# Dense experts in blocks of four rows of every expert, with the combine weights spread once

## The chip, the cores and the metric

The kernel runs on one core of one Trainium2 chip. The metric is the device time of one execution in microseconds; three runs of the kernel before lie between 1003.51 and 1005.74 us, with a median of 1005.56. The names of the engines are those of the profile: PE is TensorE (PEld its weight loads), DVE is VectorE, ACT is ScalarE, POOL is GpSimd, SP is SyncE, whose queue issues most of the DMAs.

## The reference

The program is a chain of four layers on x (8 sequences of 128 tokens, 256 channels): a WKV recurrence, an attention layer with 8 experts, a quantised cross attention, and a second experts layer. The change lies in the last one alone:

```python
logits = x @ gate_weight.T                       # 1024 tokens, 32 experts
probs = softmax(logits)
topv, topi = top_k(probs, 8)
topv = topv / clip(topv.sum(-1), 1e-12)
scaled = topv * layer_alpha
active = scaled >= 0.05                          # TAU
fallback = arange(8) == argmax(scaled)           # where no one is active
active = active | empty & fallback
routing_weights = topv * active
routing_weights = routing_weights / clip(routing_weights.sum(-1), 1e-12)
combine[token, topi] += routing_weights          # 1024 x 32
for w_gu, w_d, c_e in experts:                   # 32 experts, 96 hidden rows each
    g, u = split(x @ w_gu.T)
    out += (silu(g) * u) @ w_d.T * c_e[:, None]
```

Here x is the layer-normed input of the layer; the sum is added to the input. Every expert is computed for every token; the combine weight is zero where an expert isn't chosen.

## The kernel before

`experts1_stage` (from L1635) runs on five engines with an instruction stream of each written out by hand and semaphores between them. The 32 x 96 = 3072 hidden rows are 24 blocks of 128 (`BLOCKS`). For each block, in two halves of 512 tokens, TensorE makes the gate rows (`gates`, 6 products of 128 x 512) and the up rows (`ups`, 6 more), ACT takes silu of the gate rows, DVE multiplies them with the up rows (`e_gated`, L1975). Products are made of a high and a low part in fp32r (`products`, L91 to L93): high by high, high by low, low by high. So the weights are rounded on ACT (`round_w`, L1730) and the remainder is taken on POOL (`split_w`, by `low`, L84), and the hidden rows are rounded on DVE (`e_h_hi`, L1982) and split on POOL (`e_h_lo`, L84).

The combine weight enters between: a hidden row belongs to an expert, so each block needs its experts' weights in its 128 rows, for 512 tokens. TensorE makes these with one product per half (L1834) of a 0/1 matrix, loaded with the block's weights, by `cT`, the weights with experts on the rows (high and low, 64 rows). DVE multiplies them in (`e_hid`, L1979), reading them from PSUM. The downward half (`down`) is 12 products of 128 x 256 into the four accumulators `e_acc`.

Order: the eight halves of the first four blocks (`AHEAD`) run gates and ups first, into SBUF copies made by ACT, while DVE works the routing out (L1912 to L84 of `combine`) on the eight chosen values of a token, then spreads them to 32 experts. The weights are then turned (L1784), the eight early halves get their spreading product and their downward half, and a loop over groups of four blocks runs for the other 20: upward half, spreading product, downward half of the half block before. Weights stand in four buffers of rounded parts and two of raw ones (`pack`), which one DMA a block fills.

Of the kernel before, what the change touches and what calls it, by code (L numbers as in the profile page):

```python
# [19 lines left out]
fp32 = mybir.dt.float32  # L20
bf16 = mybir.dt.bfloat16
f32r = mybir.dt.float32r
u32 = mybir.dt.uint32
# [1608 lines left out]
AHEAD = 4  # L1632


def experts1_stage(nc, k, io):  # L1635
    with Memory(nc) as m:
# [3 lines left out]
        iota = m.sb("e_iota", [P, E1])  # L1640
        alpha = m.sb("alpha", [P, 1])
        probs = m.sb("e_probs", [P, B, E1])
        row = {n: m.sb("e_row_" + n, [P, B]) for n in ("max", "sum", "inv", "topsum", "topinv", "best", "idle", "first", "wsum", "winv")}
        top, top_i, top_f = m.sb("e_top", [P, B, K1]), m.sb("e_top_i", [P, B, K1], u32), m.sb("e_top_f", [P, B, K1])
        scaled, active, is_best = m.sb("scaled", [P, B, K1]), m.sb("active", [P, B, K1]), m.sb("is_best", [P, B, K1])
        where, fallback = m.sb("where", [P, B, K1]), m.sb("fallback", [P, B, K1])
        weight = m.sb("weight", [P, B, K1])
        spread = m.sb("spread", [P, B, E1, K1])
        combine = m.sb("combine", [P, B, E1])
        combine2 = m.sb("combine2", [P, B, 2, E1], f32r)  # L1650
        cT = m.sb("cT", [2 * E1, T], f32r)
        yT_hi, yT_lo = m.sb("e_yT_hi", [P, CB, T], f32r), m.sb("e_yT_lo", [P, CB, T], f32r)

        pack = [m.sb(f"pack{i}", [P, PACK + P]) for i in range(2)]
        w_hi = [m.sb(f"e_w_hi{i}", [P, PACK + P], f32r) for i in range(AHEAD)]
        w_lo = [m.sb(f"e_w_lo{i}", [P, PACK], f32r) for i in range(AHEAD)]
        early = [m.sb(f"e_early{i}", [P, 512]) for i in range(2 * AHEAD)]
        early_up = [m.sb(f"e_early_up{i}", [P, 512]) for i in range(2 * AHEAD)]
        silu = [m.sb(f"e_silu{i}", [P, 512]) for i in range(2)]
        gated = [m.sb(f"e_gated{i}", [P, 512]) for i in range(2)]  # L1660
# [4 lines left out]
        acc = [m.ps(f"e_acc{i}", [P, 2, C]) for i in range(4)]  # L1665

        s = lambda name: m.sem("e_" + name)
        consts_in, gate_in = s("consts_in"), s("gate_in")
        rstd_step, y_done = s("rstd"), s("y")
        turned, yT_out, logits_made, route, exp_done = s("turned"), s("yT_out"), s("logits"), s("route"), s("exp")  # L1670
        yT_split, c_split, c_turned, cT_out = s("yT_split"), s("c_split"), s("c_turned"), s("cT_out")
        w_in = [s(f"w_in{i}") for i in range(2)]
        w_hi_done, w_lo_done = s("w_hi"), s("w_lo")
        gates_made, ups_made, c_made, up_out = s("gates_made"), s("ups_made"), s("c_made"), s("up_out")
# [3 lines left out]
        def blocks(eng, step, last_apart=False):  # L1678

            for r in range(AHEAD):  # L1680
                step(r, r)
            with eng.Fori(1, BLOCKS // AHEAD - last_apart) as i:
                for r in range(AHEAD):
                    step(AHEAD * i + r, r)
            if last_apart:
                for r in range(AHEAD):
                    step(BLOCKS - AHEAD + r, r)

        def is_early(blk):
            return isinstance(blk, int) and blk < AHEAD  # L1690

        def bank(blk, par, h, what):


            n = 2 * (blk if is_early(blk) else AHEAD + par) + h
            if not is_early(blk):
                return ring[(3 * n + what) % 4]
            return ring[n % 4] if what == 2 else ring[(2 * n + what) % 4]

        def next_split(blk, par, do):  # L1700

            if isinstance(blk, int) and not AHEAD <= blk + AHEAD - 1 < BLOCKS:
                return
            do(blk + AHEAD - 1, (par - 1) % AHEAD)

        with nc.Block() as block:  # L1706

            @block.sync
            def _(sp):
                sp.dma_start(gate_w[:, :, :], io["gate_w1"].rearrange("(cb p) e -> p cb e", p=P)).then_inc(gate_in, 16)  # L1710
                sp.dma_start(iota[:, :], io["iota"]).then_inc(consts_in, 16)
                sp.dma_start(alpha[:, :], io["alpha"]).then_inc(consts_in, 16)

                def load(blk, par):
                    par %= 2
                    wait_past(sp, w_lo_done, blk - 1)
                    sp.dma_start(pack[par][:, :], io["pack"][bass.ds(blk, 1), :, :].rearrange("o p n -> (o p) n")).then_inc(w_in[par], 16)

                blocks(sp, load)
                for j in range(4):  # L1720
                    sp.wait_ge(x_done, j + 1)
                    sp.dma_start(io["out"][2 * j:2 * j + 2].rearrange("b s c -> s b c"), k.x1[:, 2 * j:2 * j + 2, :]).then_inc(out_done, 16)
                sp.wait_ge(out_done, 64)

            @block.scalar
            def _(act):
                def round_w(blk, par):
                    act.wait_ge(w_in[par % 2], 16 * earlier(blk, par % 2) + 16)
                    wait_past(act, added, 2 * (blk - AHEAD + 1))
                    act.activation(w_hi[par][:, :], pack[par % 2][:, :], ACT.Copy).then_inc(w_hi_done, 1)  # L1730

                round_w(0, 0)
                for h in range(2):
                    for c in range(CB):
                        n = CB * h + c
                        act.wait_ge(turned, n + 1)
                        act.activation(yT[:, c, 512 * h:512 * (h + 1)], ring[n][:, :], ACT.Copy).then_inc(yT_out, 1)
                for r in range(1, AHEAD):
                    round_w(r, r)
                act.wait_ge(route, 2)  # L1740
                act.activation(probs[:, :, :], probs[:, :, :], ACT.Exp).then_inc(exp_done, 1)
                for n in range(2 * AHEAD):
                    act.wait_ge(gates_made, n + 1)
                    act.activation(early[n][:, :], bank(n // 2, n // 2, n % 2, 0)[:, :], ACT.Silu).then_inc(silu_done, 1)
                    act.wait_ge(ups_made, n + 1)
                    act.activation(early_up[n][:, :], bank(n // 2, n // 2, n % 2, 1)[:, :], ACT.Copy).then_inc(up_out, 1)

                act.wait_ge(c_turned, 2)
                for h in range(2):
                    act.activation(cT[:, 512 * h:512 * (h + 1)], acc[h][0:2 * E1, :, :].rearrange("p r c -> p (r c)"), ACT.Copy)\  # L1750
                        .then_inc(cT_out, 1)

                def work(blk, par):
                    for h in range(2):
                        n = 2 * blk + h
                        if not is_early(blk):
                            act.wait_ge(gates_made, n + 1)
                            wait_past(act, gated_done, n - 1)
                            act.activation(silu[h][:, :], bank(blk, par, h, 0)[:, :], ACT.Silu).then_inc(silu_done, 1)  # L1759
                    next_split(blk, par, round_w)  # L1760
# [337 lines left out]
```

## Time and profile before

| what | value |
| --- | --- |
| median of the runs | 1005.56 us |
| span of the profiled execution, first to last instruction | 1001.8 us |
| last experts layer, from its first weights' DMA to the end | about 735 to 1001.8 us |
| PE busy in the span | 819.9 us (82%) |
| DVE, ACT, POOL busy | 656.8, 437.0, 488.6 us |
| mean granted TensorE clock | 0.902 |
| median time to landing of a block's weights (448 KB) | 3.3 us |

The time of a run is longer than the span, since it holds what lies around the first and the last instruction; the profiled execution's own time is not listed beside its span. A matmul's shown duration is longer than the spacing to the next, since matmuls are pipelined: read spacings from the start times. "L93 <- e_yT_hi, e_w_lo" are names without buffer numbers. The granted clock is a share of 2.4 GHz: 0.50 is 1.2 GHz.

### The profile page before, as it was taken

To read this page: it belongs to the slowest core of one execution; us is meant where nothing else is said; L and a number is where in the kernel's file an instruction comes from. 1 tells how busy PE (TensorE), PEld (TensorE's weight loads), DVE (VectorE), ACT (ScalarE), POOL (GpSimd) and SP (SyncE) were. 2 spreads that over 40 slices of the span, in tenths; PEclk is the share of its full clock that TensorE was granted. 3 is DMA by queue.
4 is the path that set the end of the run, shared out by engine and by line. 5 is a ranking of instruction groups with operands and counts; after the bars stand their busy time and mean duration, and the time that the engine had idled before them with its cause. 6 is when DMAs were issued, how large, how long until landed. Compare 5 with 4: busy or idle time off the path is not lost. (4 is left out here: it accounts for less than half of the span.)

```text
span 1001.8 us, 16829 instructions
## 1 busy us (share of the span) xinstructions
PE 819.9 (82%) x5227; PEld 710.8 (71%) x5243; DVE 656.8 (66%) x1256; ACT 437.0 (44%) x1101; POOL 488.6 (49%) x399
## 2 busy tenths in 40 slices
PE   4315899999996169999999970599759799999996
PEld 3114788888885069999999970377557677777775
DVE  7985565665653459999999966678757633433333
ACT  4643555555561135655555541588625122212210
POOL 3744743433433556556556538545260744444442
PEclk9757999999996579999999995699859899999999
DMA  4014000000005447777777713000021111111101
GB/s 175 0 24 141 1 2 1 0 0 0 0 1 189 178 138 205 219 207 210 217 205 215 211 48 110 1 1 0 2 64 49 37 56 37 55 44 48 55 0 42
DMA packets 40454, 79.82 MB, mean 80 GB/s; under 512 B 5984, under 2 KB 20448, under 8 KB 40416
## 3 DMA queue, kind: packets, MB, share of 16 engines
q1 hardware_dynamic: 33968, 70.57, 23.6%
q10 hardware_dynamic: 4912, 4.59, 1.3%
q0 software_dynamic: 1536, 4.20, 1.3%
q8 instruction: 18, 0.29, 0.1%
q14 instruction: 20, 0.16, 0.0%
HBM read 68.33 MB, written 11.01 MB: 79 GB/s over the span
## 5 line engine op out<-in xcount | busy, mean ns | idle before, releaser
L84 POOL TENSOR_TENSOR c_w_lo<-c_w,c_w_hi 128x512 fp32r<-128x512 f32 x105 | 140.0, 1334 | 97.2 <-ACT c_w_hi L959 96.0
L84 POOL TENSOR_TENSOR e_h_lo<-e_hid,e_h_hi 128x512 fp32r<-128x512 f32 x48 | 64.8, 1349 | 137.1 <-DVE e_h_hi L1982 137.1
L91 PE MATMUL gu_ps<-xT_hi,c_w_hi 128*128 128x256 f32 x420 | 121.1, 288 | 1.4 <-DVE xT_lo L84 1.4
L92 PE MATMUL gu_ps<-xT_lo,c_w_hi 128*128 128x256 f32 x420 | 119.7, 285 | 0.0
L93 PE MATMUL gu_ps<-xT_hi,c_w_lo 128*128 128x256 f32 x420 | 119.7, 285 | 0.0
L1975 DVE TENSOR_TENSOR e_gated<-e_ring,e_silu 128x512 f32<-128x512 f32 x40 | 27.7, 691 | 115.3 <-PE e_ring L93 115.3
L84 DVE TENSOR_TENSOR c_w_lo<-c_w,c_w_hi 128x256 fp32r<-128x256 f32 x105 | 99.9, 952 | 3.2 <-ACT c_w_hi L959 3.2
L959 ACT ACTIVATE c_w_hi<-c_w 128x768 fp32r<-128x768 f32 x105 | 88.0, 840 | 9.1 <-ACT ys L968 9.1
L1759 ACT ACTIVATE e_silu<-e_ring 128x512 f32<-128x512 f32 x40 | 24.0, 599 | 154.9 <-PE e_ring L93 154.9
L690 POOL TENSOR_TENSOR probs_n<-probs,rinv 128x512 f32<-128x512 f32 x32 | 33.3, 1041 | 107.1 <-DVE rinv L758 107.1
L91 PEld LDWEIGHTS gu_ps<-xT_hi,c_w_hi 128*128 128x128 f32 x420 | 81.6, 194 | 1.8 <-DVE xT_lo L84 1.8
L92 PEld LDWEIGHTS gu_ps<-xT_lo,c_w_hi 128*128 128x128 f32 x420 | 81.6, 194 | 0.0
L93 PEld LDWEIGHTS gu_ps<-xT_hi,c_w_lo 128*128 128x128 f32 x420 | 81.5, 194 | 0.0
L979 ACT ACTIVATE silu<-gu_ps 128x256 f32<-128x256 f32 x105 | 40.1, 382 | 94.8 <-PE gu_ps L93 94.8
L91 PE MATMUL e_ring<-e_yT_hi,e_w_hi 128*128 128x512 f32 x192 | 76.7, 399 | 0.0
L92 PE MATMUL e_ring<-e_yT_lo,e_w_hi 128*128 128x512 f32 x192 | 76.4, 398 | 0.0
L93 PE MATMUL e_ring<-e_yT_hi,e_w_lo 128*128 128x512 f32 x192 | 75.8, 395 | 0.0
L91 PE MATMUL e_acc<-e_w_hi,e_h_hi 128*128 128x256 f32 x192 | 60.0, 313 | 7.3 <-POOL e_h_lo L84 7.3
L84 DVE TENSOR_TENSOR c_h_lo<-hid,c_h_hi 128x256 fp32r<-128x256 f32 x105 | 57.4, 547 | 3.6
L91 PE MATMUL ey_ps<-c_w_hi,c_h_hi 128*128 128x256 f32 x210 | 59.5, 283 | 0.3 <-DVE c_h_lo L84 0.3
L92 PE MATMUL ey_ps<-c_w_lo,c_h_hi 128*128 128x256 f32 x210 | 59.4, 283 | 0.0
L93 PE MATMUL ey_ps<-c_w_hi,c_h_lo 128*128 128x256 f32 x210 | 59.4, 283 | 0.0
(311 smaller groups left out, 2466.0 us busy)
## 6 DMA issues: line engine op xcount, KB each, us to landing
c_w<-in_pack SPq DMA_DIRECT2D x105, 384.0 KB, 3.5
pack<-in_pack SPq DMA_DIRECT2D x24, 448.0 KB, 3.3
x_slots<-zeros SPq DMA_DIRECT2D x4, 960.0 KB, 7.8
xs<-x_slots SPq DMA_DIRECT2D x15, 256.0 KB, 3.4
y_slots<-ys ACTq DMA_DIRECT2D x15, 256.0 KB, 3.5
w_stage<-in_wo SPq DMA_DIRECT2D x4, 512.0 KB, 5.3
x<-in_x SPq DMA_DIRECT2D x2, 512.0 KB, 4.9
a_stage<-in_wq SPq DMA_DIRECT2D x2, 512.0 KB, 8.5
```

The lines of the kernel that those rows point to most:

```text
L84: return eng.tensor_tensor(out, x, high.bitcast(fp32), ALU.subtract)
L91: pe.matmul(out, sh, mh, start=first, stop=False, skip_group_check=True)
L92: pe.matmul(out, sh, ml, start=False, stop=False, skip_group_check=True)
L93: return pe.matmul(out, sl, mh, start=False, stop=last, skip_group_check=True)
L690: pool.tensor_tensor(pn[g % 2][:, :, :], probs[g % 2][:, :, :], rinv[:, G0 * g:G0 * (g + 1)].unsqueeze(2).to_broadcast([P, G0, P]), ALU.mu ...
L959: act.activation(w_hi[f][:, :], w[f][:, :], ACT.Copy).then_inc(w_hi_done, 1)
L979: act.activation(silu[i][:, :], gu_ps[f % RING][:, 0, :], ACT.Silu).then_inc(silu_done, 1)
L1759: act.activation(silu[h][:, :], bank(blk, par, h, 0)[:, :], ACT.Silu).then_inc(silu_done, 1)
L1975: dve.tensor_tensor(gated[h][:, :], up_of[:, :], silu_of[:, :], ALU.mult).then_inc(gated_done, 1)
```

## The change

The blocks are cut differently: block b holds rows 4b to 4b + 3 of each of the 32 experts. So every block has the same expert in the same row, and one 128 x 1024 tile (`share`) with the combine weights, each expert's four times, serves all blocks. It is made once: DVE writes `combine` four times over, eight products with the identity turn it, ACT copies it to SBUF. DVE multiplies it in from SBUF (`hide`). The product L1834 goes, the 0/1 matrix too.

The downward half of block b runs behind the upward half of block b + 2 (`BEHIND`) throughout. Two blocks' upward halves run before the routing ends, not four, with no SBUF copies of them; `gate` on DVE is put between the routing's steps for the first halves. Upward and downward weights come by DMAs of their own (256 and 128 KB), two buffers each, rounded and split apart.

The routing works on all 32 columns: the eight largest are found, replaced in a copy by -1, and the mask is what was replaced; the first largest for the fallback likewise. The division by the softmax's sum goes, since it cancels. The high part of the tokens comes from PSUM on ACT, the low part from PSUM on DVE, without POOL. The logits' first half starts after two of the four copies of the turned tokens.

```diff
-AHEAD = 4
+ROWS = P // E1
+BEHIND = 2
...
+                    if upward(blk + BEHIND):
+                        silus(blk + BEHIND, par, 0)
+                    if upward(blk + 1):
+                        round_down(blk + 1, 1 - par)
+                    if upward(blk + BEHIND):
+                        silus(blk + BEHIND, par, 1)
+                    if upward(blk + BEHIND + 1):
+                        round_up(blk + BEHIND + 1, 1 - par)
+
+                blocks(work)
+                with act.Fori(1, BLOCKS // 2 - 2) as i:
+                    for r in range(2):
+                        work(2 * i + r, r)
+                for blk in range(BLOCKS - 4, BLOCKS):
+                    work(blk, blk % 2)
...
-                    pe.matmul(bank(blk, par, h, 2)[:, :], w_hi[par][0:2 * E1, PACK:PACK + P], cT[:, 512 * h:512 * (h + 1)],
-                              start=True, stop=True).then_inc(c_made, 1)
...
+                        pe.wait_ge(up_lo_done, blk + 1)
+                    wait_past(pe, silu_done, n - 1)
+                    multiply(ring[2 * h][:, :], par, h, 0).then_inc(gates_made, 1)
+                    wait_past(pe, gated_done, n - 1)
+                    multiply(ring[2 * h + 1][:, :], par, h, 1).then_inc(ups_made, 1)
...
-                with pe.Fori(1, BLOCKS // AHEAD) as i:
-                    for r in range(AHEAD):
-                        up(AHEAD * i + r, r, 0)
-                        down(AHEAD * i + r - 1, (r - 1) % AHEAD, 1, False, False)
-                        up(AHEAD * i + r, r, 1)
-                        down(AHEAD * i + r, r, 0, False, False)
-                down(BLOCKS - 1, AHEAD - 1, 1, False, True)
+                pe.wait_ge(combined, 1)
+                for b in range(B):
+                    t = pe.matmul(acc[b // HB][:, b % HB // 2, P * (b % 2):P * (b % 2 + 1)],
+                                  combine[:, b, :, :].rearrange("p e r -> p (e r)"), k.ident[:, :],
+                                  start=True, stop=True)
+                    if b % HB == HB - 1:
+                        t.then_inc(share_made, 1)
+
+                def work(blk, par):
+                    first, last = isinstance(blk, int) and blk == 0, isinstance(blk, int) and blk == BLOCKS - 1
+                    for h in range(2):
+                        if upward(blk + BEHIND):
+                            up(blk + BEHIND, par, h)
+                        down(blk, par, h, first, last)
+
+                blocks(work)
+                rest(pe, work)
...
-                    for h in range(2):
-                        n = 2 * blk + h
-                        pool.wait_ge(hi_done, n + 1)
-                        low(pool, h_lo[h][:, :], hid[h][:, :], h_hi[h][:, :]).then_inc(lo_done, 1)
-                    next_split(blk, par, split_w)
-
-                blocks(pool, work, last_apart=True)
+                    split_h(blk, 0)
+                    if upward(blk + 1):
+                        split_down(blk + 1, 1 - par)
+                    split_h(blk, 1)
+                    if upward(blk + BEHIND + 1):
+                        split_up(blk + BEHIND + 1, 1 - par)
...
+                def gate(blk, par, h):
+                    n = 2 * blk + h
+                    dve.wait_ge(silu_done, n + 1)
+                    dve.wait_ge(ups_made, n + 1)
+                    dve.tensor_tensor(gated[2 * par + h][:, :], ring[2 * h + 1][:, :], silu[h][:, :], ALU.mult).then_inc(gated_done, 1)
...
+                dve.tensor_tensor(combine[:, :, :, :], weight[:, :, :].unsqueeze(3).to_broadcast([P, B, E1, ROWS]),
+                                  row["winv"][:, :].unsqueeze(2).unsqueeze(3).to_broadcast([P, B, E1, ROWS]), ALU.mult).then_inc(combined, 1)
+                gate(1, 1, 0)
+                gate(1, 1, 1)
...
+                def hide(blk, par, h):
+                    n = 2 * blk + h
+                    if isinstance(blk, int) and blk == 0:
+                        dve.wait_ge(share_out, h + 1)
+                    dve.wait_ge(gated_done, n + 1)
+                    wait_past(dve, lo_done, n - 1)
+                    dve.tensor_tensor(hid[h][:, :], gated[2 * par + h][:, :], share[:, 512 * h:512 * (h + 1)], ALU.mult).then_inc(hid_done, 1)
+                    dve.wait_ge(hid_done, n + 1)
+                    wait_past(dve, added, n - 1)
+                    dve.tensor_copy(h_hi[h][:, :], hid[h][:, :]).then_inc(hi_done, 1)
 
                 def work(blk, par):
                     for h in range(2):
-                        n = 2 * blk + h
-                        dve.wait_ge(silu_done, n + 1)
-                        if is_early(blk):
-                            dve.wait_ge(up_out, n + 1)
-                            up_of, silu_of = early_up[n], early[n]
-                        else:
-                            dve.wait_ge(ups_made, n + 1)
-                            up_of, silu_of = bank(blk, par, h, 1), silu[h]
-                        dve.tensor_tensor(gated[h][:, :], up_of[:, :], silu_of[:, :], ALU.mult).then_inc(gated_done, 1)
-                        dve.wait_ge(c_made, n + 1)
-                        dve.wait_ge(gated_done, n + 1)
-                        wait_past(dve, lo_done, n - 1)
-                        dve.tensor_tensor(hid[h][:, :], bank(blk, par, h, 2)[:, :], gated[h][:, :], ALU.mult).then_inc(hid_done, 1)
-                        dve.wait_ge(hid_done, n + 1)
-                        wait_past(dve, added, n - 1)
-                        dve.tensor_copy(h_hi[h][:, :], hid[h][:, :]).then_inc(hi_done, 1)
-
-                blocks(dve, work)
-                dve.wait_ge(added, 2 * BLOCKS)
+                        hide(blk, par, h)
+                        if upward(blk + BEHIND):
+                            gate(blk + BEHIND, par, h)
+
+                blocks(work)
+                rest(dve, work)
...
-    gate = gate_up[:, :I1].reshape(BLOCKS, P, CB, P).transpose(0, 3, 2, 1).reshape(BLOCKS, P, CB * P)
-    up = gate_up[:, I1:].reshape(BLOCKS, P, CB, P).transpose(0, 3, 2, 1).reshape(BLOCKS, P, CB * P)
-    down = down.transpose(0, 2, 1).reshape(BLOCKS, P, C)
-    expert = np.arange(BLOCKS * P).reshape(BLOCKS, 1, P) // I1
-    one = (expert == np.arange(P)[None, :, None] % E1).astype(np.float32)
-    return dict(pack=np.concatenate([gate, up, down, one], 2))
+    blocked = lambda w: w.reshape(E1, BLOCKS, ROWS, -1).transpose(1, 0, 2, 3).reshape(BLOCKS, P, -1)
+    columns = lambda w: blocked(w).reshape(BLOCKS, P, CB, P).transpose(0, 3, 2, 1).reshape(BLOCKS, P, CB * P)
+    return dict(up=np.concatenate([columns(gate_up[:, :I1]), columns(gate_up[:, I1:])], 2),
+                down=blocked(down.transpose(0, 2, 1)))
```

On TensorE, in the loop, where an upward half meets a downward half. Before (`e_ring` is PSUM for the upward products, `e_acc` the accumulators, `e_w` a block's weights):

```order
L91 MATMUL e_ring<-e_yT_hi,e_w_hi 128x512
L92 MATMUL e_ring<-e_yT_lo,e_w_hi 128x512
L93 MATMUL e_ring<-e_yT_hi,e_w_lo 128x512
L1834 MATMUL e_ring<-cT,e_w_hi 128x512
L1840 REGISTER_ALU
L91 MATMUL e_acc<-e_w_hi,e_h_hi 128x256
L92 MATMUL e_acc<-e_w_lo,e_h_hi 128x256
```

Now:

```order
L91 MATMUL e_ring<-e_yT_hi,up_hi 128x512
L92 MATMUL e_ring<-e_yT_lo,up_hi 128x512
L93 MATMUL e_ring<-e_yT_hi,up_lo 128x512
L1811 ISA
L1813 REGISTER_ALU
L91 MATMUL e_acc<-down_hi,e_h_hi 128x256
L92 MATMUL e_acc<-down_lo,e_h_hi 128x256
```

The spreading product is gone from between them; the downward half is that of two blocks before.

On DVE, at the head of the loop. Before:

```order
L1975 TENSOR_TENSOR e_gated<-e_ring,e_silu 128x512
L79 REGISTER_ALU
L1979 TENSOR_TENSOR e_hid<-e_ring,e_gated 128x512
L1982 CAST e_h_hi<-e_hid 128x512
L1968 REGISTER_ALU
```

Now:

```order
L79 REGISTER_ALU
L1961 TENSOR_TENSOR e_hid<-e_gated,share 128x512
L1964 CAST e_h_hi<-e_hid 128x512
L1897 ISA
L1899 TENSOR_TENSOR e_gated<-e_ring,e_silu 128x512
```

The hidden multiply of block b now stands ahead of the gating of block b + 2, and both its inputs are SBUF tiles.

On POOL, in the loop. Before:

```order
L84 TENSOR_TENSOR e_h_lo<-e_hid,e_h_hi 128x512
L1882 REGISTER_ALU
L84 TENSOR_TENSOR e_h_lo<-e_hid,e_h_hi 128x512
L1870 REGISTER_ALU
L84 TENSOR_TENSOR e_w_lo<-pack,e_w_hi 128x768
```

Now:

```order
L84 TENSOR_TENSOR e_h_lo<-e_hid,e_h_hi 128x512
L1858 REGISTER_ALU
L84 TENSOR_TENSOR down_lo<-down_in,down_hi 128x256
L1862 REGISTER_ALU
L84 TENSOR_TENSOR e_h_lo<-e_hid,e_h_hi 128x512
L1854 REGISTER_ALU
L84 TENSOR_TENSOR up_lo<-up_in,up_hi 128x512
```

The weights' split is in two parts, and the upward part, of block b + 3, is the last thing in a block, behind both splits of hidden rows.

## Rows read from the trace of the kernel before

**Rows 1.** Busy time by stretch: us, then each engine's, PEclk, DMA share, GB/s.

```profile
798.00:992.00 194.00, 194.00 (x1008) 153.20 (x1006) 72.24 (x120) 38.22 (x57) 83.48 (x58) 0.99 0.12 38
```

**Rows 2.** Timeline of PE in one half block: start us, us, instruction [idle before].

```profile
848.23 0.40 PE L91 MATMUL e_ring<-e_yT_hi,e_w_hi 128*128 128x512 f32 x1
...
850.75 0.39 PE L93 MATMUL e_ring<-e_yT_hi,e_w_lo 128*128 128x512 f32 x1
851.07 0.50 PE L1834 MATMUL e_ring<-cT,e_w_hi 64*128 64x512 f32 x1
851.50 0.38 PE L91 MATMUL e_acc<-e_w_hi,e_h_hi 128*128 128x256 f32 x1
851.72 0.28 PE L92 MATMUL e_acc<-e_w_lo,e_h_hi 128*128 128x256 f32 x1
...
853.03 0.40 PE L91 MATMUL e_ring<-e_yT_hi,e_w_hi 128*128 128x512 f32 x1
```

**Rows 3.** Timeline of ACT, DVE and POOL in the next half.

```profile
854.61 0.60 ACT L1759 ACTIVATE e_silu<-e_ring 128x512 f32<-128x512 f32 x1 [4.12 <-PE e_ring L93]
855.11 0.94 ACT L1730 ACTIVATE e_w_hi<-pack 128x896 fp32r<-128x896 f32 x1
856.04 0.69 DVE L1975 TENSOR_TENSOR e_gated<-e_ring,e_silu 128x512 f32<-128x512 f32 x1 [2.76 <-PE e_ring L93]
856.82 0.69 DVE L1979 TENSOR_TENSOR e_hid<-e_ring,e_gated 128x512 f32<-128x512 f32 x1
857.55 0.43 DVE L1982 CAST e_h_hi<-e_hid 128x512 fp32r<-128x512 f32 x1
858.06 1.29 POOL L84 TENSOR_TENSOR e_h_lo<-e_hid,e_h_hi 128x512 fp32r<-128x512 f32 x1 [3.40 <-DVE e_h_hi L1982]
```

**Rows 4.** Timeline of PE in the first experts layer, upward to downward products.

```profile
500.02 0.28 PE L93 MATMUL gu_ps<-xT_hi,c_w_lo 128*128 128x256 f32 x1
500.14 0.28 PE L91 MATMUL ey_ps<-c_w_hi,c_h_hi 128*128 128x256 f32 x1
```

**Rows 5.** One tile's instructions (e_gated): ns minimum/median/maximum, first and last start.

```profile
L1975 DVE TENSOR_TENSOR e_gated<-e_early_up,e_early x8: 677/684/2328, 772.0 to 793.7; 128x512 f32<-128x512 f32 x8
```

**Rows 6.** The same for c_w_lo, the weights' remainder in the first experts layer.

```profile
L84 DVE TENSOR_TENSOR c_w_lo<-c_w,c_w_hi x105: 409/1159/1331, 340.6 to 589.7; 128x256 fp32r<-128x256 f32 x105
L84 POOL TENSOR_TENSOR c_w_lo<-c_w,c_w_hi x105: 1258/1303/1575, 353.4 to 589.1; 128x512 fp32r<-128x512 f32 x105
```

**Rows 7.** Timeline of PE and ACT at the start of the layer.

```profile
743.28 7.01 PE L1776 MATMUL e_acc<-e_gate_w,e_yT 128*128 128x32 f32 x32 [0.78 <-ACT e_yT L1737]
...
750.10 0.77 PE L91 MATMUL e_ring<-e_yT_hi,e_w_hi 128*128 128x512 f32 x1
...
753.52 0.40 ACT L1741 ACTIVATE e_probs<-e_probs 128x256 f32<-128x256 f32 x1
...
773.80 1.03 PE L1784 MATMUL e_acc<-ident,combine 128*64 128x128 f32 x8
```

**Rows 8.** Groups of DVE's routing: count, busy us, mean ns, idle before.

```profile
L1926 DVE FIND_INDEX8 e_top_i<-e_top,e_probs 128x8 uint32<-128x32 f32 x8 | 1.3, 187 | 0.0
L1923 DVE MAX8 e_top<-e_probs 128x8 f32<-128x32 f32 x8 | 0.8, 178 | 0.0
L1914 DVE TENSOR_TENSOR e_probs<-e_acc,e_row_max 128x256 f32<-128x256 f32 x1 | 0.4, 424 | 0.0
L1947 DVE TENSOR_REDUCE e_row_wsum<-weight 128x8 f32<-128x64 f32 x1 | 0.2, 221 | 0.0
```

**Rows 9.** Busy time by stretch, columns as in rows 1, after a pause.

```profile
798.35:803.00 4.65, 4.65 (x17) 3.66 (x15) 0.00 (x0) 0.60 (x1) 2.20 (x2) 0.63 0.25 81
```

**Rows 10.** Timeline: two of PE's pauses, and the additions of the output.

```profile
797.18 0.39 PE L91 MATMUL e_acc<-e_w_hi,e_h_hi 128*128 128x256 f32 x1 [1.96 <-POOL e_h_lo L84]
...
993.59 0.39 PE L91 MATMUL e_acc<-e_w_hi,e_h_hi 128*128 128x256 f32 x1 [1.40 <-POOL e_h_lo L84]
...
995.32 2.48 DVE L1987 TENSOR_TENSOR x<-x,e_acc 128x512 f32<-128x512 f32 x4 [3.13 <-PE e_acc L93]
```

More of the change, by code:

```diff
@@ L1654, in experts1_stage @@
[L1654 to L1658, printed above, removed]
+        row = {n: m.sb("e_row_" + n, [P, B]) for n in ("max", "topsum", "topinv", "any", "idle", "wsum", "winv")}
+        top, best = m.sb("e_top", [P, B, K1]), m.sb("e_best", [P, B, K1])
@@ L1681, in blocks @@
                 step(r, r)
[L1682 to L1704, printed above, removed]
+        def rest(eng, step):
+            with eng.Fori(1, BLOCKS // 2 - 1) as i:
+                for r in range(2):
+                    step(2 * i + r, r)
+            for r in range(2):
+                step(BLOCKS - 2 + r, r)
+        def upward(blk):
+            return not isinstance(blk, int) or blk < BLOCKS
@@ L1726, in _ @@
             def _(act):
[L1727 to L1732, printed above, removed]
-                for h in range(2):
[L1734 to L1746, printed above, removed]
@@ L1762, in _, with round_up, round_down @@
-                blocks(act, work, last_apart=True)
+                def round_up(blk, par):
+                    act.wait_ge(up_w_in[par], 16 * earlier(blk, par) + 16)
+                    wait_past(act, ups_made, 2 * (blk - 1))
+                    act.activation(up_hi[par][:, :], up_in[par][:, :], ACT.Copy).then_inc(up_hi_done, 1)
+                def round_down(blk, par):
+                    act.wait_ge(down_w_in[par], 16 * earlier(blk, par) + 16)
+                    wait_past(act, added, 2 * (blk - 1))
+                    act.activation(down_hi[par][:, :], down_in[par][:, :], ACT.Copy).then_inc(down_hi_done, 1)
@@ new lines, in silus @@
+                def silus(blk, par, h):
+                    n = 2 * blk + h
+                    act.wait_ge(gates_made, n + 1)
+                    wait_past(act, gated_done, n - 1)
+                    act.activation(silu[h][:, :], ring[2 * h][:, :], ACT.Silu).then_inc(silu_done, 1)
+                round_up(0, 0)
+                for n in range(2 * CB):
+                    act.wait_ge(turned, n + 1)
+                    act.activation(yT[:, n % CB, 512 * (n // CB):512 * (n // CB + 1)], ring[n][:, :], ACT.Copy).then_inc(yT_out, 1)
@@ new lines, in _ @@
+                split_up(2, 0)
+                def work(blk, par):
+                    split_h(blk, 0)
[5 more added lines that the diff above has]
+                blocks(work)
+                with pool.Fori(1, BLOCKS // 2 - 2) as i:
+                    for r in range(2):
+                        work(2 * i + r, r)
```

251 lines of the change are left out of this document (111 added, 140 removed).

## The prediction

> **What bounds the kernel now.** I read busy time by stretch first. From 798 to 992 us, the loop over the experts of the second layer, TensorE is busy 194.00 of 194.00 us at a granted clock of 0.99; DVE is busy 72, ACT 38, POOL 83 [rows 1]. So there time is what TensorE's queue holds, as long as nothing makes it wait, and the timeline of one half block (512 tokens) shows what it holds [rows 2]. The half starts at 848.23 and the next at 853.03: 4.80 us. The 12 upward products (gate and up) run from 848.23 until 850.98 (the last starts at 850.75 and takes one spacing of 0.23): 2.75 us. Then 0.09 us pass, the one product that spreads the combine weights (64 rows instead of 128) starts at 851.07, and the first downward product starts 0.43 us later, its successor 0.22 after that. The 12 downward products end 1.53 us after their first start. In the first experts layer, where a downward product follows an upward one directly, the start follows 0.12 us later, with no pause [rows 4].
>
> **The loop, per half.** Removed: the spreading product. By its columns alone it is one spacing, 0.23 us. By rows 2 it is 0.09 + 0.43, and the downward 12 then should take 12 x 0.12 = 1.43 instead of 1.53: 0.62 us. I take 0.62, since rows 4 show a change between two products of 128 rows without any loss; the lower end is 0.23. The Trainium skill, "TensorEngine Tiling (Array Packing)", Key Properties, says that a change of tiling mode, not of the tile alone, drains the engine; this product is the only one of 64 rows in the loop, and the pauses on both sides of it agree. By that rule the sum is the 0.62; without it, the 0.23.
> So a half is 2.75 + 1.43 = 4.18 us and a block 8.36 (before 9.59), if two chains keep up.
>
> Chain one, weights. Block b+3's upward weights are rounded on ACT behind the silu of block b+2's second half and split on POOL. Let T be the end of that half's gate products. In rows 2 and 3 the half of 853.03 ends its gates at 854.40, silu starts at 854.61 (T + 0.21), the next ACT instruction 0.50 later (T + 0.71); 512 columns cost about what silu takes, 0.60: T + 1.31. POOL follows about 0.08 later (the cast ends at 857.98, POOL starts at 858.06), and 1.29 us for 512 columns is T + 2.68; with 0.08 for the way to TensorE T + 2.76. TensorE has 1.37 us of up products and 1.43 of downward ones until it needs them: T + 2.80. It just fits: cost 0. If POOL takes 1.575, the maximum of 105 such splits in the first experts layer [rows 6], it is late by 0.25 per block, 5 us in 22 blocks.
>
> Chain two, hidden rows. DVE now multiplies two SBUF tiles (gated and share), where before it read PSUM. Let U be the end of the up products. The gating multiply starts at U + 0.26 (855.78 to 856.04) and ends at U + 0.95; alone the hidden multiply would end at U + 1.66. But POOL is at the split above until T + 2.68, which is U + 1.31. Such a multiply takes 0.68 us alone and 2.33 behind POOL in the early blocks of before [rows 5], and in the first experts layer a subtraction of this kind takes 0.41 at least and 1.16 at the median, while POOL's stays at 1.26 to 1.58 [rows 6]. So I let DVE wait until U + 1.31: hidden multiply to U + 2.0, cast (0.04 + 0.43) to 2.47, POOL 0.08 + 1.29 to 3.84, to TensorE 3.92. TensorE comes to this downward half after 1.43 + 2.75, at U + 4.18. It is hidden by 0.26; the other half of the block meets no split there. Cost 0 by these rows, since two blocks of delay are what covers it.
> The Trainium skill, "SBUF — State Buffer", Who interferes with whom, speaks against this edit: a DVE instruction with two inputs in SBUF contends with a GpSimd instruction that reads SBUF, and the later one is blocked until the first is done. The trace agrees, 2.33 us against 0.68. By the rule the wait is there in each block, and the sum changes only if it outgrows the 0.26.
>
> The weights' DMAs become two a block, each freed a block ahead by POOL; SP's queue holds the two kinds in the order in which POOL frees them. Each is freed about one block, 8.36 us, before ACT rounds it; I cost them at nothing, and without that cover a late load would stand in chain one at its full delay.
>
> **The start.** TensorE may start the logits after two of four ACT copies of the turned tokens: 2 x 0.55 = 1.1 us earlier than 743.28; the rest of the way moves with it, so the first upward product is at 749.0 instead of 750.10 [rows 7]. Before, eight halves go ahead of the routing and end at 773.80: 23.7 us, of which 96 x 0.229 = 22.0 are products at full clock and 1.7 the half clock at the start. Now four halves go ahead: 11.0 + 1.7, until 761.7. Routing on DVE starts with the logits, at 749.0: two instructions of 256 columns (0.46 each with the wait) and the exponential (0.40, plus 0.1) until 750.4. Then 8 maxima and 16 match instructions at 0.11 and 0.16 us (the match replacement is not in the trace; finding indices is the nearest, 0.19 long and overlapped), 3.4 us; eight of 256 columns at 0.46, 3.7; eight small at 0.23, 1.8; two gatings 1.5; the spread of 1024 columns, 1.2 by twice 0.69 less its overhead [rows 3, 8]. That is 11.6, plus 1.0 for waits on POOL's splits: 763.0. The nearest bounds are 11 and the 18 us that it takes before from the exponential (753.52) to the turn of the weights. So TensorE waits 1.3 us. Eight products then spread the weights: 1.03 us by the eight turns of before, 3.5 by the 16 logit products in 7.01 [rows 7]; I take 2.5. The loop starts at 765.5.
>
> **The loop and the end.** 22 blocks of 8.36 are 183.9; for the clock after the wait I add 1.7, the loss in 798.35 to 803.00, where 4.65 us ran at 0.63 [rows 9]: 951.1. The last upward half ended 1.43 before, at 949.7. The last two blocks have only downward halves. The first of them waits for gating, hidden multiply, cast and split (0.95 + 0.71 + 0.47 + 1.37 + 0.08 = 3.6 us; TensorE waited 1.40 at this place before [rows 10]); each of the other three follows 1.43 (TensorE's bound) to 2.5 us (hidden multiply, cast and split one after another) later, and I take 2.5, as all three use SBUF; the last products take 1.5. 949.7 + 3.6 + 7.5 + 1.5 = 962.3. Before, the output takes from 995.32 to 1001.8, 6.5 us; two of its four additions (2.48 us together) now run before TensorE ends: 5.3. The span becomes 967.6, 34.2 less than 1001.8. Runs shown have a median of 1005.56, 3.8 above the profiled span; with the same 3.8 around it: **971 us**. As a check: 48 spreading products at 0.62 are 29.8 of the 34.2; the rest is the shorter waits around the routing.
>
> **Rivals.**
> *A chain is late in each block.* Its slack is 0.04 and 0.26 us. For it: DVE's wait on POOL (rows 5, 6) and a loop with weights only two deep. Against it: POOL's 4.6 us and DVE's 3.6 us fit in a block of 8.36. With POOL at 1.575 for splits it is 5 us, with 0.65 a block (both of DVE's SBUF instructions waiting) 14: 976 to 985.
> *Only the columns are saved.* If the pauses of rows 2 come from the change between upward and downward work and not from the 64 rows, 48 x 0.39 = 19 us stay: 990. Rows 4 speak against it.
> *Routing is no shorter.* At 18 us it ends at 768.4 instead of 763.0, and the clock falls again: + 7: 978.
> *Slower.* A pause in each block, with the clock behind it. Place: the upward products of each block, behind the weights' split. Before, the pause of 1.96 us that ended at 797.18 was followed by the stretch at 0.63 that lost 1.7 us [rows 9, 10]. If a chain is late by 1.4 us a block, and each pause is followed by such a loss, a block costs 3.1 more and 22 blocks 68: 1039. It decides from 1.6 us a block in all. Against it: neither chain reaches more than 0.65.
> *The change doesn't remove the product*: excluded, no product of 64 rows is left in TensorE's order.
>
> **How the numbers follow.** Forecast 0.62; late chain 0.20; columns only 0.06; routing 0.07; slower 0.05. The bounds of the loop's start (2 earlier to 7 later) and of the tail (3 earlier) give 962 to 982 for the first; with most of the late chain and the routing, and the columns at its edge, 962 to 990. A measurement of this kernel can tell about 0.3%, 3 us. Faster 0.93; within it 0.02, the late chain grown to some 1.6 us a block without the clock; slower 0.05.
>
> **What would show it.** Half blocks 4.18 us apart; no pause ahead of the first downward product; hidden multiplies at 0.69 and about 1.0 to 1.3 in turn; the loop's start near 765; four downward halves at the end about 2.5 apart. Wrong: TensorE waiting on POOL's up_lo in each block, or a clock under 0.95 in the loop.

## The result, and the profile after

The kernel after takes 969.56 us in the median of four runs (968.04 to 973.56), beside 1004.68 for the kernel before in the median of its four (one run more than the three named at the head). The ratio is 0.9655, with a 95% interval from 0.9636 to 0.9674. The forecast was 971 us, with a range from 962 to 990. The profiled execution has a span of 966.9 us, where the prediction's sum was 967.6; before it was 1001.8. The mean granted clock of the span is 0.904.

Busy time by stretch, of the kernel after. The columns are those of [rows 1].

```profile
765.00:798.00 33.00, 33.00 (x189) 28.90 (x188) 14.08 (x23) 9.12 (x18) 17.24 (x16) 1.00 0.17 48
798.00:950.00 152.00, 152.00 (x863) 133.30 (x862) 67.42 (x108) 35.86 (x71) 82.75 (x72) 1.00 0.14 42
```

TensorE is still the bound: from 765 to 950 us it is busy all of the time (the second number of each row), at a granted clock of 1.00. As in [rows 1], then, time is what its queue holds, and that can be read off the starts in its timeline. Below is one block of the kernel after, from the last downward product of the block before (the first line) to the first product of the next (the last line).

```profile
858.55 0.28 PE L93 MATMUL e_acc<-down_hi,e_h_lo 128*128 128x256 f32 x1
858.69 0.49 PE L91 MATMUL e_ring<-e_yT_hi,up_hi 128*128 128x512 f32 x1
859.02 0.40 PE L92 MATMUL e_ring<-e_yT_lo,up_hi 128*128 128x512 f32 x1
...
861.30 0.39 PE L93 MATMUL e_ring<-e_yT_hi,up_lo 128*128 128x512 f32 x1
861.53 0.28 PE L91 MATMUL e_acc<-down_hi,e_h_hi 128*128 128x256 f32 x1
861.64 0.28 PE L92 MATMUL e_acc<-down_lo,e_h_hi 128*128 128x256 f32 x1
...
862.96 0.40 PE L91 MATMUL e_ring<-e_yT_hi,up_hi 128*128 128x512 f32 x1
...
867.17 0.49 PE L91 MATMUL e_ring<-e_yT_hi,up_hi 128*128 128x512 f32 x1
```

The halves take 4.27 us (858.69 to 862.96) and 4.21 (862.96 to 867.17), where [rows 2] had 4.80. Both pauses of [rows 2] are gone: the last upward product starts at 861.30, the first downward one 0.23 later, and its successor 0.11 after that. A block is 8.48 us, 0.12 more than the predicted 8.36, and the lines show where that is. Ahead of 858.69 the spacing is 0.14 instead of 0.12, and behind it 0.33 instead of 0.23. The first product of the second half, at 862.96, is shown with 0.40 instead of 0.49 and has neither.

Why the block's first product is late is seen on the other engines. This is the timeline of ACT, DVE and POOL of the kernel after in the half before it; it answers to [rows 3].

```profile
856.08 0.60 ACT L1738 ACTIVATE e_silu<-e_ring 128x512 f32<-128x512 f32 x1 [3.20 <-PE e_ring L93]
856.57 0.62 ACT L1727 ACTIVATE up_hi<-up_in 128x512 fp32r<-128x512 f32 x1
857.27 1.29 POOL L84 TENSOR_TENSOR up_lo<-up_in,up_hi 128x512 fp32r<-128x512 f32 x1 [0.82 <-ACT up_hi L1727]
...
858.12 0.99 DVE L1961 TENSOR_TENSOR e_hid<-e_gated,share 128x512 f32<-128x512 f32 x1
...
862.40 0.68 DVE L1961 TENSOR_TENSOR e_hid<-e_gated,share 128x512 f32<-128x512 f32 x1
```

The chain is silu (856.08), rounding of block b+3's upward weights (856.57), split on POOL (857.27), which ends at 858.56. TensorE's product follows at 858.69. The hidden multiply at 858.12, which runs into that split, takes 0.99 us; the next, at 862.40, with no split beside it, takes 0.68.

At the start of the layer, the timeline of TensorE in the kernel after answers to [rows 7]:

```profile
749.01 0.77 PE L91 MATMUL e_ring<-e_yT_hi,up_hi 128*128 128x512 f32 x1
...
762.43 0.39 PE L93 MATMUL e_ring<-e_yT_hi,up_lo 128*128 128x512 f32 x1
763.64 2.05 PE L1829 MATMUL e_acc<-ident,combine 128*128 128x128 f32 x16 [0.82 <-DVE combine L1950]
765.45 0.48 PE L91 MATMUL e_ring<-e_yT_hi,up_hi 128*128 128x512 f32 x1
```

Routing ends with the multiply that makes `combine`, and TensorE waits 0.82 us for it. The spread is 16 records in 2.05 us, and the loop starts at 765.45.

At the end, TensorE's pauses and the output's additions in the kernel after answer to [rows 10]:

```profile
954.30 0.39 PE L91 MATMUL e_acc<-down_hi,e_h_hi 128*128 128x256 f32 x1 [2.21 <-POOL e_h_lo L84]
956.86 0.39 PE L91 MATMUL e_acc<-down_hi,e_h_hi 128*128 128x256 f32 x1 [0.86 <-POOL e_h_lo L84]
958.89 0.39 PE L91 MATMUL e_acc<-down_hi,e_h_hi 128*128 128x256 f32 x1 [0.34 <-POOL e_h_lo L84]
960.54 0.39 PE L91 MATMUL e_acc<-down_hi,e_h_hi 128*128 128x256 f32 x1
960.62 1.28 DVE L1976 TENSOR_TENSOR x<-x,e_acc 128x512 f32<-128x512 f32 x2 [1.50 <-PE e_acc L93]
962.28 1.28 DVE L1976 TENSOR_TENSOR x<-x,e_acc 128x512 f32<-128x512 f32 x2 [0.37 <-PE e_acc L93]
```

The four downward halves that are left start at 954.30, 956.86, 958.89 and 960.54, each behind POOL's split of its hidden rows. The three pauses shown are 2.21, 0.86 and 0.34 us; the last half waits too, though no pause is shown with it: its split on POOL starts at 959.20 and takes 1.29, and the spacing ahead of 960.54 is 0.23 instead of 0.12. Two of the four additions run before TensorE ends.

### The profile page after: what moved, and what is told of

It is laid out like the page before. It is cut to its first block and busy times, and to the rows that moved or that the text cites. A ratio compares the mean times of both kernels' runs of the same rounds, so it can differ in the third digit from the quotient of the medians.

```text
span 966.9 us, 17028 instructions
## 1 busy us (share of the span) xinstructions
PE 793.0 (82%) x5187; PEld 705.2 (73%) x5203; DVE 652.1 (67%) x1249; ACT 433.8 (45%) x1121; POOL 490.9 (51%) x422
## 5 line engine op out<-in xcount | busy, mean ns | idle before, releaser
L1899 DVE TENSOR_TENSOR e_gated<-e_ring,e_silu 128x512 f32<-128x512 f32 x48 | 33.1, 691 | 102.5 <-PE e_ring L93 102.5
L1738 ACT ACTIVATE e_silu<-e_ring 128x512 f32<-128x512 f32 x48 | 28.7, 599 | 146.7 <-PE e_ring L93 146.6
L91 PE MATMUL e_ring<-e_yT_hi,up_hi 128*128 128x512 f32 x192 | 78.6, 409 | 0.0
L92 PE MATMUL e_ring<-e_yT_lo,up_hi 128*128 128x512 f32 x192 | 76.1, 396 | 0.0
L93 PE MATMUL e_ring<-e_yT_hi,up_lo 128*128 128x512 f32 x192 | 75.7, 395 | 0.0
L684 POOL TENSOR_TENSOR rot<-by_cos,by_sin 128x512 f32<-128x512 f32 x40 | 51.2, 1289 | 14.9 <-DVE by_sin L745 14.0
L758 DVE RECIPROCAL rinv<-rsum 128x4 f32<-128x4 f32 x32 | 5.7, 179 | 78.0 <-ACT probs L526 78.0
```

The source lines that it names most:

```text
L91: pe.matmul(out, sh, mh, start=first, stop=False, skip_group_check=True)
L92: pe.matmul(out, sh, ml, start=False, stop=False, skip_group_check=True)
L93: return pe.matmul(out, sl, mh, start=False, stop=last, skip_group_check=True)
L684: pool.tensor_tensor(rot[i][:, :, :], by_cos[i][:, :, :], by_sin[i][:, :, :], ALU.add).then_inc(rot_done, 1)
L758: dve.reciprocal(rinv[:, G0 * g:G0 * (g + 1)], rsum[:, G0 * g:G0 * (g + 1)]).then_inc(rinv_done, 1)
L1738: act.activation(silu[h][:, :], ring[2 * h][:, :], ACT.Silu).then_inc(silu_done, 1)
```

## The experiments

The theory was the prediction's: each half lost 0.62 us to the 64-row product, 0.23 for its columns and 0.39 because it is of 64 rows; the two chains keep up, the weights' only just. The rivals: only the columns are saved, a chain that grows, a routing that is hidden anyway, and pauses that bring the clock down. The start of the layer differs by up to 2.8 us between profiled executions (the gate weights' DMA is issued at 735.25 to 738.06), though the layers ahead of it are the same in all. Where a few microseconds matter I therefore also give the layer alone, from that DMA to the span's end, in the one profiled execution of each kernel; it still holds what the clock does in the layer: 266.45 us before, 230.88 after, and 230.83 when the kernel after was run and profiled once more (971.58 us in five runs, ratio 0.9678, 0.9659 to 0.9696).

**A 64-row product put back into each upward half**, into a PSUM bank whose content has been read already; and **the same with 128 rows**. The edit, shortened:

```diff
+ pe.wait_ge(silu_done, n + 1)
+ pe.matmul(ring[2 * h][:, :], up_hi[par][0:64, 0:P],
+           yT_hi[0:64, 0, 512 * h:512 * (h + 1)], start=True, stop=True)
# in the second kernel 0:128 for 0:64, twice
```

> The changed kernel with one more product of 64 rows and 512 columns in every half block, behind its upward products, into the gate bank that silu has already read; nothing uses its result. Theory (a product of 64 rows costs its 0.23 us of columns and the pauses of the change of row count, 0.62 in all): a half goes from 4.23 to about 4.80 us (a block from 8.47 to 9.58: the 0.11 us late weights' split of each block gets cover), 22 blocks 24.4 us, and up to 2 more in the four halves ahead of the routing: 994 to 996 us. Rival (only the columns count; the pauses of the kernel before came from the change between upward and downward work): 0.23 per half, 22 blocks by 0.35 us, 977 to 978 us.

> The same additional product per half block, with 128 rows instead of 64; nothing uses its result. Theory: no change of row count, so it costs its columns, 0.23 us a half; a block goes from 8.47 to 8.82 us, 22 blocks 7.7 us: 977 to 978 us. Rival (any third kind of product between upward and downward work brings the pauses): as with 64 rows, 994 to 996 us.

With 64 rows: 992.96 us, ratio 0.9891 (0.9873 to 0.9909). With 128 rows: 979.58 us, ratio 0.9743 (0.9726 to 0.9759). TensorE's timeline around the extra product (L1809), first of the kernel with 64 rows, then of the one with 128, each from the first product of a half to that of the next:

```profile
854.64 0.40 PE L91 MATMUL e_ring<-e_yT_hi,up_hi 128*128 128x512 f32 x1
...
857.16 0.39 PE L93 MATMUL e_ring<-e_yT_hi,up_lo 128*128 128x512 f32 x1
857.48 0.50 PE L1809 MATMUL e_ring<-e_yT_hi,up_hi 64*128 64x512 f32 x1
857.91 0.38 PE L91 MATMUL e_acc<-down_hi,e_h_hi 128*128 128x256 f32 x1
858.13 0.28 PE L92 MATMUL e_acc<-down_lo,e_h_hi 128*128 128x256 f32 x1
...
859.44 0.40 PE L91 MATMUL e_ring<-e_yT_hi,up_hi 128*128 128x512 f32 x1
```

```profile
855.62 0.40 PE L91 MATMUL e_ring<-e_yT_hi,up_hi 128*128 128x512 f32 x1
...
858.14 0.39 PE L93 MATMUL e_ring<-e_yT_hi,up_lo 128*128 128x512 f32 x1
858.37 0.39 PE L1809 MATMUL e_ring<-e_yT_hi,up_hi 128*128 128x512 f32 x1
858.60 0.28 PE L91 MATMUL e_acc<-down_hi,e_h_hi 128*128 128x256 f32 x1
858.71 0.28 PE L92 MATMUL e_acc<-down_lo,e_h_hi 128*128 128x256 f32 x1
...
860.03 0.40 PE L91 MATMUL e_ring<-e_yT_hi,up_hi 128*128 128x512 f32 x1
```

From the last upward product to the second downward one it is 0.97 us with 64 rows and 0.57 with 128: 0.40 for the rows alone, with the same columns and the same neighbours. The halves are 4.80 and 4.41 us (4.79 in the half before the 4.80), so the loop is as forecast: a block takes 9.59 and 8.81 us. The two times miss their forecasts by 1 to 2 us, on opposite sides. The traces, of one execution each, show differences of that size outside of the loop, in the clock. In the profiled execution with 64 rows the granted clock over the logits (742.66 to 746.60) is 0.87, where it is 0.50 after, and the first upward product comes 10.31 us behind the gate weights' DMA instead of 12.99. From that product to the end it takes 24.25 us more than after, and 22 longer blocks were put at 24.4. In the profiled execution with 128 rows the clock falls to 0.50 in the last halves (966.00 to 970.00), where it stays at 1.00 after. So the pauses belong to the 64 rows, and the rival by which they come from the change between upward and downward work falls.

**The kernel before, with its spreading product widened to 128 rows** by zeros below the combine weights (shortened; `...` and some waits are left out):

```diff
- cT = m.sb("cT", [2 * E1, T], f32r)
+ cT = m.sb("cT", [P, T], f32r)
+ dve.memset(cT[2 * E1:P, :].bitcast(fp32), 0.0).then_inc(cT_zero, 1)
- pe.matmul(..., w_hi[par][0:2 * E1, PACK:PACK + P], ...)
+ pe.matmul(..., w_hi[par][:, PACK:PACK + P], ...)
```

> The kernel before with its spreading product widened to 128 rows: the combine weights are padded with 64 rows of zeros, the output is the same. Theory (the pauses belong to the 64 rows): a half goes from 4.79 to about 4.41 us, 40 halves of the loop 15 us, the early eight some 2 more: 986 to 990 us. Rival (the pauses come from the third kind of product or from its wait on the gating): 4.79 stays, 1004 us.

987.58 us, ratio 0.9833 (0.9818 to 0.9848). TensorE's timeline of this kernel around the product (L1836):

```profile
858.25 0.39 PE L93 MATMUL e_ring<-e_yT_hi,e_w_lo 128*128 128x512 f32 x1
858.47 0.39 PE L1836 MATMUL e_ring<-cT,e_w_hi 128*128 128x512 f32 x1
858.70 0.28 PE L91 MATMUL e_acc<-e_w_hi,e_h_hi 128*128 128x256 f32 x1
858.81 0.28 PE L92 MATMUL e_acc<-e_w_lo,e_h_hi 128*128 128x256 f32 x1
```

The spacings are 0.22, 0.23 and 0.11, where [rows 2] has 0.32, 0.43 and 0.22. About half of the whole gain is to be had by multiplying 64 more rows of zeros: 1004.15 (the kernel before beside it) less 987.58 is 16.6 us, of 35.1.

**The weights' chain moved ahead** in the kernel after: ACT rounds block b+3's upward weights behind the first half's silu, and POOL splits them between the two halves' hidden rows (the calls are shortened).

```diff
  silus(blk + 2, 0)            # ACT
+ round_up(blk + 3)
  round_down(...)
  silus(blk + 2, 1)
- round_up(blk + 3)
  split_h(blk, 0)              # POOL
+ split_up(blk + 3)
- split_down(blk + 1)
  split_h(blk, 1)
- split_up(blk + 3)
+ split_down(blk + 1)
```

> The changed kernel with the upward weights of block b + 3 rounded on ACT behind the silu of block b + 2's first half instead of its second, and split on POOL between the two splits of hidden rows; the downward weights' split goes last instead. Theory (each block is late by 0.11 us because this split ends 0.13 us before TensorE's first product): the first product of a block no longer pauses, a block goes from 8.47 to 8.36 us, 22 blocks 2.4 us: 967 us; the hidden multiply that waits on POOL becomes that of the second half. Rival (the 0.11 us is the turn from downward to upward weights itself, or the loop's own): 8.47 stays, 969.6 us.

966.86 us (966.24 to 967.89), ratio 0.9622 (0.9608 to 0.9635). TensorE's timeline of this kernel at the start of a block, and one block later:

```profile
850.24 0.28 PE L93 MATMUL e_acc<-down_hi,e_h_lo 128*128 128x256 f32 x1
850.36 0.40 PE L91 MATMUL e_ring<-e_yT_hi,up_hi 128*128 128x512 f32 x1
...
858.72 0.40 PE L91 MATMUL e_ring<-e_yT_hi,up_hi 128*128 128x512 f32 x1
```

The block is 8.36 us, as the sum of its products says, and the spacing ahead of it 0.12. The layer alone takes 228.88 us, 2.0 less than after; 22 blocks of 0.12 are 2.6. The trace shows where the rest went. The first of the last halves that has to wait starts 215.82 us behind the gate weights' DMA (at 953.04), 2.46 earlier than in the kernel after (218.28, at 954.30). Behind its pause of 2.20 us the clock falls in this execution; in the kernel after, behind 2.21, it doesn't (1.00 from 954.30 to 962.10). Busy time of this kernel there:

```profile
955.00:957.50 2.50, 2.50 (x12) 2.44 (x12) 1.35 (x2) 0.00 (x0) 2.14 (x3) 0.50 0.02 7
```

So the 0.12 was this chain. DVE's longer hidden multiply moved with the split: in this kernel's timeline of POOL and DVE it stands beside the split that starts at 853.22, and the one in the other half is back at 0.68.

```profile
853.22 1.30 POOL L84 TENSOR_TENSOR up_lo<-up_in,up_hi 128x512 fp32r<-128x512 f32 x1 [0.91 <-ACT up_hi L1727]
...
853.98 1.09 DVE L1961 TENSOR_TENSOR e_hid<-e_gated,share 128x512 f32<-128x512 f32 x1
```

**The weights' chain made longer**: in the kernel after, POOL makes the upward remainder twice, the first time into a spare tile.

```diff
+ low(pool, spare[:, :], up_in[par][:, :], up_hi[par][:, :])
  low(pool, up_lo[par][:, :], up_in[par][:, :], up_hi[par][:, :])
```

> The changed kernel with POOL taking the upward weights' remainder twice, first into a tile that nobody reads: 1.29 us more in the chain that ends 0.13 us before TensorE's first product of a block. Theory (this chain is the tight one, and TensorE's clock stays up through a pause of 1.4 us in each block): a block goes from 8.47 to 9.76 us, 22 blocks 28.4 us: 998 us. Rival 1 (the clock falls behind each pause and costs some 1.7 us more a block, the slow case of the prediction): 1035 us. Rival 2 (the chain isn't the one TensorE waits for, there is slack left): under 975 us.

1006.67 us in eight runs, ratio 1.0028 (1.0014 to 1.0041): the delay takes back the whole gain. Busy time of the loop in this kernel, and then its timeline of POOL, DVE and TensorE's first products:

```profile
770.00:950.00 180.00, 153.70 (x859) 132.59 (x857) 82.97 (x107) 36.35 (x72) 111.21 (x90) 1.00 0.13 39
```

```profile
849.65 0.49 PE L91 MATMUL e_ring<-e_yT_hi,up_hi 128*128 128x512 f32 x1 [1.54 <-POOL up_lo L84]
...
856.73 1.29 POOL L84 TENSOR_TENSOR spare<-up_in,up_hi 128x512 fp32r<-128x512 f32 x1 [0.83 <-ACT up_hi L1728]
857.57 0.99 DVE L1963 TENSOR_TENSOR e_hid<-e_gated,share 128x512 f32<-128x512 f32 x1
857.97 1.71 POOL L84 TENSOR_TENSOR up_lo<-up_in,up_hi 128x512 fp32r<-128x512 f32 x1
858.60 1.37 DVE L1966 CAST e_h_hi<-e_hid 128x512 fp32r<-128x512 f32 x1
...
859.81 0.49 PE L91 MATMUL e_ring<-e_yT_hi,up_hi 128*128 128x512 f32 x1 [1.53 <-POOL up_lo L84]
```

The block is 10.16 us (849.65 to 859.81), 1.68 more than after, though the added instruction is 1.29; the theory's 998 us is missed by that (22 blocks of 0.39 are 8.6). The second split takes 1.71: by the times DVE's hidden multiply, which came while the first split ran, gets in between the two, and then the cast waits in turn (1.37 instead of 0.43). So there is no slack in this chain that could take up the added time, which was one rival; it comes out whole, and more. The other rival, the clock, falls as well: TensorE pauses 1.5 us in each block, and the granted clock from 770 to 950 is 1.00.

**Routing made longer**: the second set of eight match replacements is done five times.

```diff
+ for again in range(4):
+     for b in range(B):
+         t = dve.match_replace(not_best[:, b, :], best[:, b, :], probs[:, b, :], -1.0)
```

> The changed kernel with the second match replacement of the routing done five times instead of once: 4 x 8 pairs of instructions at 0.16 us, 5.3 us with their waits, all on DVE behind the gating of the second half; results unchanged. Theory (TensorE waits for the combine weights with only 0.8 us of pause, so a longer routing is paid in full, and a pause of 6 us lets the clock fall): + 5.3 and 1.7 to 2.5 for the clock: 976.5 to 977.5 us. Rival (the two blocks of delay cover it): 970 us.

975.89 us (974.52 to 977.38), ratio 0.9717 (0.9702 to 0.9732); the layer alone 237.67, 6.8 more than after. TensorE's timeline at the spread, and busy time around it, both of this kernel:

```profile
770.80 3.53 PE L1829 MATMUL e_acc<-ident,combine 128*128 128x128 f32 x16 [5.95 <-DVE combine L1954]
```

```profile
767.80:770.80 3.00, 0.00 (x1) 0.01 (x1) 2.83 (x7) 0.00 (x0) 0.00 (x0) 0.50 0.11 42
770.80:774.30 3.50, 3.50 (x17) 3.50 (x18) 1.87 (x4) 0.60 (x1) 0.00 (x0) 0.55 0.00 0
```

The 32 added replacements are 5.1 us (0.16 each), and the pause grows by just that, from 0.82 to 5.95: routing is what TensorE waits for at this place. The clock falls within the longer pause (0.50 over its last 3 us) and is 0.55 for the 3.5 us behind it; the spread takes 3.53 us instead of 2.05. From 774.30 it is 1.00 again. Behind the 0.82 us of the kernel after it was 1.00 throughout (763.60 to 768.00). The pause and the spread together are 6.6 of the 6.8 us. The time of 975.89 is 0.6 below the forecast, and only 4.3 above the kernel after, run on the same chip (971.58); both times hold the start of the layer, and what makes 4.3 of 6.8 is not shown.

**The tail shortened**: the moved chain of above, and on DVE the hidden multiply of a half goes ahead of the gating of the half three halves on, behind which it stood. At the end, the hidden rows of the first of the last four halves then no longer come behind the last gating. The second part, shortened:

```diff
- for h in range(2):
-     hide(blk, par, h)
-     gate(blk + 2, par, h)
+ hide(blk, par, 0); gate(blk + 1, 1 - par, 1)
+ hide(blk, par, 1); gate(blk + 2, par, 0)
```

> The weights' split moved early as in the kernel before this, and on DVE the hidden multiply and cast of a half ahead of the gating of the half three later, instead of behind it (its inputs are there by then). Theory: a block stays at 8.36 us; at the end the first of the last four downward halves no longer waits 2.2 us, the later ones still come at the pace of DVE and POOL, pauses of 3.4 us in all become 2 to 2.6: 965 to 966 us. Rival (the end is paced by DVE and POOL alone, the pauses only move): 967 us. A worse rival: the cast, now earlier, holds up the gating behind it until the downward half two before is added, and TensorE pauses in the loop: over 968 us.

964.67 us (963.43 to 966.0), ratio 0.961 (0.9597 to 0.9623). All of the pauses that TensorE's timeline shows at the end of this kernel:

```profile
951.39 0.38 PE L91 MATMUL e_acc<-down_hi,e_h_hi 128*128 128x256 f32 x1 [0.88 <-POOL e_h_lo L84]
953.94 0.38 PE L91 MATMUL e_acc<-down_hi,e_h_hi 128*128 128x256 f32 x1 [0.87 <-POOL e_h_lo L84]
```

They are 1.75 us in all, where the kernel after has 3.41; the first of the four halves waits no more. From the end of the last upward half to that of TensorE's products it takes 9.65 us (947.48 to 957.13), in the kernel after 11.57 (950.51 to 962.08), both at a clock of 1.00. The two moves together are worth these 1.9 us: the moved chain changes the order of POOL's splits there too, and what the hidden multiply's move does alone was not run. The layer alone is 226.43 us, 4.5 less than after. This kernel beats the kernel after, 964.67 to 971.58 on the same chip. That it beats the kernel with the moved chain alone (966.86, run on another chip) the times don't show: the intervals of the ratios overlap.

## Why the prediction was right

**The product of 64 rows.** The term was 48 times 0.62 us, 29.8 of 34.2, and it is what happened: a half is 4.18 us where no chain is late (8.36 a block with the moved chain), the product brought back costs 0.61 a half (4.79), and 0.4 of that goes with the rows. The Trainium skill, "TensorEngine Tiling (Array Packing)", Key Properties, says that a change of mode drains the engine; the two kernels with the same columns, 4.79 and 4.41, agree that the change has a price. What the engine does in that time no row shows.

**The weights' chain.** With T for the end of a half's gate products, as in the prediction, it was put at T + 2.76 against T + 2.80, with a cost of nothing. By the trace after, T is 855.86 (854.49 + 1.37), the silu follows 0.22 later, the rounding takes 0.62 instead of 0.60, and from the split's end to TensorE it is 0.13 instead of 0.08: the product stands at T + 2.83. It is late by 0.03 (0.02 by the spacing), and a first product that is late costs 0.10 more in its own spacing: 0.12 a block, 2.6 us. The mechanism and the place were right, and an estimated slack of 0.04 was no reason for a cost of zero.

**The hidden rows' chain.** DVE waits for POOL in each block, 0.99 against 0.68, and TensorE waits nowhere in the loop for hidden rows, as predicted. The Trainium skill, "SBUF — State Buffer", Who interferes with whom, says that whoever comes second waits; the trace agrees, and in the kernel with two splits it holds in both directions (0.99, 1.71, 1.37).

**The start.** The first upward product was forecast for 749.0 and is at 749.01, which is luck: from the gate weights' DMA (735.35 before, 736.02 after) it is 1.76 us earlier, where the term was 1.1, and that DMA came 0.67 later. The four halves ahead of the routing end at 762.8 (762.43 + 0.39) instead of 761.7, since the clock stays at 0.50 for 5.3 us of them (749.01 to 754.28), where it was 3.9 before; that costs 2.7 us, and 1.7 was put in. The routing ends at 763.59 instead of 763.0; so the wait is 0.82, not 1.3. The spread is 2.05 us, not 2.5. The clock after this wait was the wrong size: 1.7 us were put in from [rows 9], and nothing came. The kernel with the longer routing shows that there is such a loss, but behind a pause of 5.95 us.

**The end.** The loop ends at 951.9 (forecast 951.1). The first of the four halves that are left starts 3.8 us behind the last upward half (950.51 to 954.30), where 3.6 was put: POOL's split takes 1.64 there instead of 1.29. The distances between the four are 2.56, 2.03 and 1.65 (2.5 each), and TensorE ends at 962.1 (962.3). The output takes 4.8 us, not 5.3. So 2.6 too little in the chain stands against 1.7 too much for the clock, 1.0 for the last halves and 0.5 for the output: that the 967.6 of the sum lies nearer to 966.9 than its terms do to theirs is luck. The 3.8 us put around the span measured 2.7 (969.56 to 966.9). 1.8 is what lies around it in each run of the kernel after; the rest is how far the profiled execution lay below its median.

**The rivals.** "Only the columns" and "routing is no shorter" fell by the runs. "A chain is late" holds with 0.12 a block instead of 0.65. "Slower" did not come, and not by its mechanism in the kernel with two splits either: a pause of 1.5 us in each block doesn't bring the clock down, so its 3.1 a block can't come that way. Its threshold of 1.6 a block holds: 1.68 are enough by themselves to lose the gain.

What stays open is what moves the clock from one execution to another outside of the loop. With it goes the start of the layer: where the gate weights' DMA is issued at 735.25 to 736.02, the granted clock is 0.64 or 0.65 from 60 to 100 us and 1.00 from 100 to 120; where it is issued at 737.67 to 738.06, it is 0.61 and 0.91. That is in every comparison of times of a few microseconds above.

## What to carry to other kernels

A small product among large ones costs what the starts of its neighbours show, not its columns; if its row count differs from theirs (here 64 among 128, the only case run), first fill it up with zeros, and then ask whether it is needed in each turn at all. A chain that just fits is priced at what one late arrival costs, and one cure, the one tried here, is to start it behind an earlier instruction.

## What the runs showed of the hardware

- A product that comes late costs more than its delay. In the kernel after, the product at 858.69 and its weight load start together, while the others' loads start up to 0.23 us ahead of their product, and its successor comes 0.33 later instead of 0.23. Around the 64-row product the loads likewise start with their product (857.48 and 857.91 in the kernel with the product put back).
- An added instruction of 1.29 us on POOL cost 1.68 a block. By the times, a two-input multiply on DVE got in between it and the next, which took 1.71 instead of 1.29.
- Pauses of 1.5 us every 10.2 us left the granted clock at 1.00, as did a single one of 0.82. Within one of 5.95 us it fell to 0.50, and behind it it was 0.55 for 3.5 us. A pause of 2.2 us near the end went both ways: 1.00 behind it in the kernel after, 0.50 from 955.00 to 957.50 in the kernel with the moved chain. So the pause's length alone doesn't tell what the clock does.
